# Queries and keys in two rounded-fp32 parts, with even and odd key tiles as pairs of matmuls in two row groups

**Trace summary.** How to read it: one execution, slowest core, us unless ns; L and a number is a source line. 1 busy time by engine, 2 the same in 40 slices (tenths; PEclk the granted TensorE clock), 3 DMA queues, 4 the chain that set the end, 5 groups by cost and what they waited for, 6 DMA issues and landing times. The chain is left out here.

```text
span 2986.1 us, 48554 instructions
## 1 busy us (share of the span) xinstructions
PE 2433.7 (82%) x16539; PEld 1531.8 (51%) x16539; DVE 1616.2 (54%) x3762; ACT 1286.6 (43%) x2743; POOL 643.2 (22%) x1060
## 2 busy tenths in 40 slices
PE   4673888988876199999983869999999999993475
PEld 2341233333335199999972525555555555552453
DVE  4686777776725111111106658677776776732833
ACT  0241655555542033333321625565665655661032
POOL 7451333333323511111110000000000000001443
PEclk6785999999985599999996969999999999996587
DMA  4256544433202423333313762232223223105365
GB/s 116 71 163 130 77 70 66 71 66 66 45 13 58 153 72 103 110 96 102 129 39 131 244 112 34 41 61 42 41 44 62 37 41 53 32 13 127 83 176 192
DMA packets 216508, 252.12 MB, mean 84 GB/s; under 512 B 38844, under 2 KB 166796, under 8 KB 216133
## 3 DMA queue, kind: packets, MB, share of 16 engines
q1 hardware_dynamic: 172614, 168.61, 26.1%
q0 software_dynamic: 19776, 44.22, 4.8%
q10 hardware_dynamic: 23872, 36.19, 3.8%
HBM read 276.06 MB, written 87.74 MB: 122 GB/s over the span
## 5 line engine op out<-in xcount | busy, mean ns | idle before, releaser
L1071 ACT ACTIVATE attn_prob<-attn_ps_scores_and_out 128x512 f32<-128x512 f32 (+3 forms) x1792 | 886.6, 554 | 678.0 <-PE attn_ps_scores_and_out L986 371.0
L771 DVE CUSTOM_DVE_ANT_0 attn_junk<-attn_ps_aux,all_bias_strip 128x1024 bf16<-128x1024 f32 x512 | 612.3, 1223 | 210.4 <-PE attn_ps_aux L754 207.5
L754 PE MATMUL attn_ps_aux<-attn_k_rows,attn_q_rows 96*128 96x512 bf16 (+3 forms) x1792 | 508.6, 372 | 108.4 <-DMA attn_k_rows<-qk_parts 71.1
L986 PE MATMUL attn_ps_scores_and_out<-attn_q_rows,attn_k_rows 122*128 122x512 bf16 (+4 forms) x1792 | 573.9, 363 | 17.9 <-ACT attn_prob L1071 12.8
L771 DVE CUSTOM_DVE_ANT_0 attn_junk<-attn_ps_aux,attn_mask 128x896 bf16<-128x896 f32 (+7 forms) x512 | 362.8, 753 | 111.3 <-PE attn_ps_aux L754 109.4
L993 PE MATMUL attn_ps_scores_and_out<-all_band,all_ident_r 128*128 128x192 f32 (+2 forms) x1280 | 338.8, 360 | 0.0
L754 PEld LDWEIGHTS attn_ps_aux<-attn_k_rows,attn_q_rows 96*128 96x128 bf16 x1792 | 131.4, 99 | 395.2 <-DVE attn_mx L771 202.7
L1606 ACT ACTIVATE experts_hidden<-experts_ps_hidden,kept_b 128x128 f32<-128x128 f32 x568 | 162.7, 368 | 346.9 <-PE experts_ps_hidden L1559 346.9
L993 PEld LDWEIGHTS attn_ps_scores_and_out<-all_band,all_ident_r 128*128 128x128 f32 x1280 | 243.7, 193 | 68.5 <-issue 0.8
L986 PEld LDWEIGHTS attn_ps_scores_and_out<-attn_q_rows,attn_k_rows 122*128 122x128 bf16 (+1 forms) x1792 | 166.5, 98 | 214.9 <-ACT attn_prob L1071 89.5
L1022 PE MATMUL attn_ps_scores_and_out<-attn_prob,attn_v 128*32 128x256 f32 x4096 | 274.1, 385 | 0.7 <-ACT attn_prob L1071 0.7
(11 more groups left out here) (234 smaller groups left out, 2424.8 us busy)
## 6 DMA issues: line engine op xcount, KB each, us to landing
experts_w<-L_ffn_W ACTq DMA_DIRECT2D x142, 1024.0 KB
qk_parts<-proj_part SPq DMA_DIRECT2D x192, 128.0 KB, 2.3
attn_q_rows<-qk_parts SPq DMA_DIRECT2D x192, 128.0 KB, 4.3
attn_k_rows<-qk_parts SPq DMA_DIRECT2D x192, 128.0 KB, 6.8
v_rows<-proj_v_stage SPq DMA_DIRECT2D x16, 1024.0 KB, 4.8
attn_v<-v_rows SPq DMA_DIRECT2D x32, 512.0 KB, 8.3
combine_y_rows<-y_rows SPq DMA_DIRECT2D x24, 512.0 KB, 7.7
experts_x_tile<-x_rows SPq DMA_DIRECT2D x71, 128.5 KB, 2.1
```

What stands on the lines that cost most here:

```text
L754: mm = pe.matmul(cols[:, h, k0:k1], qst[g % G][0:PROD, j + h, qt * P:(qt + 1) * P], kst[g % G][0:PROD, j + h, k0:k1], start=True, stop=True)
L771: ins = dve.tensor_tensor_reduce(junk[:, n % 4, h * w:(h + 1) * w], cols[:, h, 0:w], added, 1.0, NEG, ALU.add, ALU.max, mx[:, g % 2, c + h ...
L986: mm = pe.matmul(bank, kst[g % G][0:KS, j, kt * P:(kt + 1) * P], qst[g % G][0:KS, j, q0:q1], start=True, stop=True)
L1071: act.activation(prob[:, n % PROB_SLOTS, at:512], psS[:, n % S_SLOTS, at:512], ACT.Exp).then_inc(probs_ready, 1)
```

**Old kernel.**

| of the profiled execution | |
|---|---|
| its own time | 2987.82 us |
| span of its profile | 2986.1 us, 48554 instructions |
| PE busy | 2433.7 us (82%), 16539 matmuls |
| PEld busy | 1531.8 us (51%) |
| DVE busy | 1616.2 us (54%) |
| ACT busy | 1286.6 us (43%) |
| POOL busy | 643.2 us (22%) |
| mean granted clock of TensorE | 0.887 |
| DMA | 252.12 MB, mean 84 GB/s |

**Reference program.**

```python
def _L0_attn_ref(x, Wq, Wk, Wv, Wo):
    q, k, v = (proj(Wq), proj(Wk), proj(Wv))        # (B, 16, S, 16), S = 1024
    q = _apply_rope(q, cos, sin)
    k = _apply_rope(k, cos, sin)
    scores = jnp.einsum('bhqd,bhkd->bhqk', q, k) * (1.0 / jnp.sqrt(16.0))
    scores = jnp.where(causal[None, None], scores, -jnp.inf)
    attn = jax.nn.softmax(scores, axis=-1)
    out = jnp.einsum('bhqk,bhkd->bhqd', attn, v)
    return jnp.einsum('bsd,ed->bse', out.transpose(0, 2, 1, 3).reshape(Bv, Sv, 256), Wo)

def _L1_attn_ref(x, Wq, bq, Wk, bk, Wv, bv, Wo, bo, et_gate, is_gate, time_bias):
    scores = jnp.einsum('bhqd,bhkd->bhqk', Q, K) / jnp.sqrt(jnp.float32(hd))
    idx = jnp.clip(pos + TB_LEN // 2, 0, TB_LEN - 1)   # pos = key - query, TB_LEN = 125
    scores = scores + sigmoid(et_gate) * time_bias[idx] + is_gate
    attn = jax.nn.softmax(scores, axis=-1)
    return matmul(attn, V).transpose(0, 2, 1, 3).reshape(Bb, Tt, D) @ Wo.T + bo
```

**Modification.**

- Queries and keys are split into two parts of rounded fp32 (F32R), three products instead of six: 48 rows. With the maximum's two rows that is 50 rows, in the second layer 64 with 14 rows of bias (a step for each key tile that lies later) instead of 24.
- These rows stand twice on the partitions, from 0 and from 64. Keys of even tiles are loaded into the lower half, keys of odd tiles into the upper; queries into both.
- A max job and a score unit become pairs of matmuls, one for each half, written to two banks. A causal max job covers the same number of even and of odd tiles, so for even query tiles one tile of keys more than before, which the mask takes out.
- A score pair needs two of the three banks. A step of the schedule holds two key tiles (8 units).
- Query and key rows have three slots instead of four; the load of a group waits for the group three before it. Bytes per group rise from 12 x 128 KB to 6 x 256 KB and 6 x 128 KB.
- The second layer's bias strip is loaded at the start of its attention, by ScalarE's queue, in blocks of 128 columns.
- In the projection the third part, with its ScalarE copy and VectorE subtraction, falls away; copies and subtractions go in three pieces that sort the key tiles by parity.

```diff
-PARTS_Q = (0, 0, 1, 0, 1, 2)
-PARTS_K = (0, 1, 0, 2, 1, 0)
+PARTS_Q = (0, 0, 1)
+PARTS_K = (0, 1, 0)
 PROD = len(PARTS_Q) * HD
-LATEST = (0.75, 0.85)
+LATEST = (0.85, 0.85)
...
-V_EXTRA, BAND_EXTRA = 480, 300
-UNITS = 4
+V_EXTRA, BAND_EXTRA = 480, 600
+UNITS = 8
 S_SLOTS, PROB_SLOTS = 3, 16
...
+QK_SLOTS = 3
...
-BIAS_ROWS = 3 * KT
+BIAS_ROWS = 2 * (KT - 1)
...
     # project
-        part = [sb(f"part{i}", [P, 2, 2, W], BF16) for i in range(3)]
-        rest = sb("rest", [P, 2, 2, W])
+        part = [sb(f"part{i}", [P, 2, 2, W], F32R) for i in range(2)]
...
-                    act.activation(part[0][:], rot[:] if rope else raw[:, p % 2], ACT.Copy).then_inc(split1, 1)
-
-                def second_part(p):
-                    act.wait_ge(rest_ready, p + 1)
...
-                    act.activation(part[1][:], rest[:], ACT.Copy).then_inc(split2, 1)
+                    for dst, src in zip(pieces_of(part[0], True), pieces_of(rot if rope else raw[:, p % 2])):
+                        act.activation(dst, src, ACT.Copy).then_inc(split1, 1)
...
     # attention
-        qst = [sb(f"q_rows{g}", [P, GH, S], BF16) for g in range(G)]
-        kst = [sb(f"k_rows{g}", [P, GH, S], BF16) for g in range(G)]
+        qst = [sb(f"q_rows{i}", [P, GH, S], F32R) for i in range(QK_SLOTS)]
+        kst = [sb(f"k_rows{i}", [P, GH, KT // 2, P], F32R) for i in range(QK_SLOTS)]
...
         def load_qk(sp, g, sem):
...
+            for par in range(2):
+                for c in range(len(PARTS_Q)):
+                    rows = slice(64 * par + c * HD, 64 * par + (c + 1) * HD)
+                    sp.dma_start(qst[g % QK_SLOTS][rows].bitcast(F32),
+                                 t.q_dram[g // G, PARTS_Q[c], heads].rearrange("h i w -> i h w")).then_inc(sem, 16)
+                    sp.dma_start(kst[g % QK_SLOTS][rows].bitcast(F32).rearrange("p h a w -> p h (a w)"),
+                                 t.k_dram[g // G, PARTS_K[c], par, heads].rearrange("h i w -> i h w")).then_inc(sem, 16)
...
         def job_columns(i, bank):
...
-            w = (qt + 1) * P if causal else S
+            w = (qt // 2 + 1) * P if causal else S // 2
...
         def pe_max(pe, g, i, bank):
...
             for h in range(heads):
-                for k0 in range(0, w, 512):
-                    k1 = min(w, k0 + 512)
-                    mm = pe.matmul(cols[:, h, k0:k1], qst[g % G][0:PROD, j + h, qt * P:(qt + 1) * P],
-                                   kst[g % G][0:PROD, j + h, k0:k1], start=True, stop=True)
+                for par in range(2):
+                    bank_no = par if causal else (par + qt + 1) % 2
+                    mm = pe.matmul(cols[:, bank_no, h * w:(h + 1) * w], q[half_rows(par, PROD), j + h, qt * P:(qt + 1) * P],
+                                   k[half_rows(par, PROD), j + h, 0:w // P, :], start=True, stop=True)
...
-                        if g >= 2:
-                            sp.wait_ge(scores_full, (g - 1) * NU)
-                        load_qk(sp, far, qk_in[far % G])
+                        for par in range(2):
+                            if g:
+                                sp.wait_ge(scores_full[par], g * NU // 2)
+                        load_qk(sp, far, qk_in[far % QK_SLOTS])
...
+            def scores(pe, g, r, a, u):
+
+                step = g * NS + step_no[r, a]
+                n = step * UNITS + 2 * u
+                if n + 1 >= S_SLOTS:
+                    pe.wait_ge(probs_ready, n + 2 - S_SLOTS)
...
+                for par in range(2):
+                    j, q0, q1 = unit(r, 2 * a + par, u)
+                    bank = psS[:, (n + par) % S_SLOTS, 512 - (q1 - q0):512]
+                    done.append(pe.matmul(bank, k[half_rows(par, KS), j, a, :], q[half_rows(par, KS), j, q0:q1],
+                                          start=True, stop=True))
+                    banks.append(bank)
+                for par in range(2):
+                    kt = 2 * a + par
+                    near = near_of(r, kt, u)
+                    if near:
+                        q0, o = unit(r, kt, u)[1], kt * P - 64
                         for i in range(2):
...
+                            done[par] = pe.matmul(banks[par][:, near[0] - q0:near[1] - q0], t.ident_r[:],
+                                                  t.band[i][:, near[0] - o:near[1] - o],
+                                                  start=False, stop=True, skip_group_check=True)
+                    done[par].then_inc(scores_full[par], 1)
```

More of the change, by code:

```diff
@@ L349, in _ @@
[L349 to L353, removed]
+                        dve.wait_ge(col_in, 64)
+                        dve.wait_ge(masks_in, 48)
@@ L505, in _ @@
                         move_x(p + 1)
-                    if p and not rope:
-                        second_part(p - 1)
                     if rope:
@@ L574, in _ @@
                         if p:
-                            dve.wait_ge(rest_ready, p)
+                            dve.wait_ge(rest_ready, PIECES * (p))
                         dve.tensor_tensor(rot[:, :, 0, :], m[0][:], m[1][:], ALU.subtract).then_inc(even_ready, 1)
-                    if p and not rope:
-                        third_part(p - 1)
                     if not rope:
@@ L621, in store_part @@
                 def store_part(s, p):
[L622 to L629, removed]
+                    sp.wait_ge((split1, rest_ready)[s], PIECES * (p + 1))
+                    for par in range(2):
+                        rows = slice(par * FREQ, (par + 1) * FREQ)
+                        sp.dma_start(t.q_dram[p // 2, s, :, rows, p % 2 * W:(p % 2 + 1) * W],
+                                     part[s][:, 0, par, :].bitcast(F32)).then_inc(part_out[s], 16)
+                        by_half = part[s][:, 1, par, :].bitcast(F32).rearrange("p (two c) -> p two c", two=2)
+                        for two in range(2):
+                            sp.dma_start(t.k_dram[p // 2, s, two, :, rows, p % 2 * (W // 2):(p % 2 + 1) * (W // 2)],
+                                         by_half[:, two]).then_inc(part_out[s], 16)
                 def store_v(p):
@@ L707, in attention @@
             rounds = [list(range(KT)) for pair in range(2)]
-        steps = [(r, kt) for r in range(2) for kt in rounds[r]]
+        steps = [(r, a) for r in range(2) for a in range(len(rounds[r]) // 2)]
         NS = len(steps)
@@ L995, in scores @@
-                mm.then_inc(scores_full, 1)
-            def times_v(pe, g, r, kt):
-                n = unit_no(g, r, kt, 0)
-                if causal and crossed(r, kt):
-                    pe.wait_ge(masked, masked_by[g, r, kt])
+                if r < TURNS and a == 0 and u == 0:
+                    pe.wait_ge(m_in[r][g % QK_SLOTS], MAX_IN * qk_times(g))
+                q, k = qst[g % QK_SLOTS], kst[g % QK_SLOTS]
+                banks, done = [], []
+                for par in range(2):
+                    j, q0, q1 = unit(r, 2 * a + par, u)
[3 more added lines that the diff above has]
+                    banks.append(bank)
@@ L1002, in times_v @@
+            def times_v(pe, g, r, a, par):
+                step = g * NS + step_no[r, a]
+                kt = 2 * a + par
+                slot = slot_of(step, par, 0)
+                if causal and crossed(r, a):
+                    pe.wait_ge(masked, masked_by[g, r, a] - 1 + par)
                 else:
-                    pe.wait_ge(probs_ready, n + UNITS)
+                    pe.wait_ge(probs_ready, (step + 1) * UNITS - 1 + par)
                 if kt == 0:
@@ L1056, in _ @@
             def _(act):
+                if not causal:
+                    for i in range(2):
+                        blocks = KT - i
+                        act.dma_start(strip_rows[:, i, 0:blocks * P].rearrange("p (b w) -> p b w", w=P),
+                                      t.strip_blocks(i, blocks)).then_inc(strip_in, 16)
                 def move(g, r):
-                    act.wait_ge(pv_done, g * NS + step_no[r, rounds[r][-1]] + 1)
+                    act.wait_ge(pv_done, 2 * (g * NS + step_no[r, len(rounds[r]) // 2 - 1] + 1))
                     if g >= 2 and r == 0:
@@ L1141, in spread_of @@
                     spread_inverse(pool, spread)
-                for s, (g, r, kt) in enumerate(places):
-                    if crossed(r, kt):
-                        for u in range(UNITS):
-                            clear_above(s * UNITS + u, kt)
-                    if g and s % NS == FOLD_AT[layer]:
+                for s, (g, r, a) in enumerate(places):
+                    for i in range(UNITS if crossed(r, a) else 0):
+                        clear_above(s, i, a)
+                    if g and s % NS == FOLD_AT:
                         fold_of(g - 1)
-                    if g and s % NS == STORE_AT[layer]:
+                    if g and s % NS == STORE_AT:
                         store_of(g - 1)
-                    if g and s % NS == SPREAD_AT[layer]:
+                    if g and s % NS == SPREAD_AT:
```

362 lines of the change are left out of this document (192 added, 170 removed).

**Effect.** New time over old: 1.184, so slower.

The changed kernel takes 3533.61 us (median of 4 runs, 3528.2 to 3559.17) beside 2989.21 us of the kernel before: ratio 1.184, 95% interval 1.178 to 1.190. It is slower by 544 us, where a gain of 200 was forecast.

A forecast was written before the change was run, and what follows sets the result against it. TensorE was taken to bound the second attention, busy 99.91 of 100 us at full clock. From 2990 us, gains of 155 (second attention), 40 (first) and 5 (projections) gave 2790 us, range 2715 to 2885.

The forecast's parts named there:

- TensorE sets the pace of the second attention: Second attention: TensorE busy 99.91 of 100 us, so less matmul work saves 49 us a group, 155 us in all.
- A pair in two row groups costs 0.22 to 0.27 us instead of 0.43.: Maximum and score matmuls, second attention: 64 overlapping pairs a group, weight load included, save 10 to 13 us a group.
- Scores need two of three banks: Score banks, second attention: ScalarE keeps one score of reserve instead of two; no separate time given.
- The larger loads should hide behind a group.: Query and key loads: more bytes and one slot fewer should hide behind a group's 35 to 49 us.
- The first attention gains 2.5 us a group.: First layer's attention: pairs spare TensorE about 6 us, wider maxima cost VectorE some 2.5; 40 us gained in all.
- The projections: Projections: one of three parts falls away but a third more bytes are stored; 5 us gained.
- Slower only if the row groups do not overlap, about 3050 us.: Rival, both attentions: pairs stay at 0.43 us, longer weight loads and scarcer banks add 2 us a group; slower 0.10.

The follow-up runs named there:

- the two that combine edits: Changed kernel with first-layer maxima earlier and inversion one step later: with the loads also cut 3409.2 us, with its real loads 3481.05 us.

**Why the prediction was wrong.**

The main cause of the measured outcome is that TensorE, whose work was made smaller, was granted a lower clock and stood idle more. Two terms of about equal size hold the loss of 544 us:

- The clock. Its mean fell from 0.98 to 0.68 in the first layer's attention and from 1.00 to 0.88 in the second's. By the trace, 399 and 258 us of TensorE's matmuls ran at 1.2 GHz instead of 2.4, before the change 24 us and none. Rows at either level (two pairs 1.15 us against 0.66, 16 products with V 1.86 against 1.01) put 43 to 46% of that down to the clock: an estimate of about 280 us.
- TensorE's waits. Its idle time in the two stretches grew from 71 to 222 us and from 8 to 131 us, 273 us in all.

The second attention also starts 49 us later, and about 55 us less work at full clock comes off. The stretches themselves grew from 574 to 844 us and from 927 to 1156 us. Taking each stretch times its clock would put 259 and 139 us down to the clock, but it shrinks the waits as well, so it is an upper bound. All this is an account and not an experiment: no run could set the clock by itself, and waits and clock may feed each other. The other runs bear it out in the second attention only: the eight changed kernels without added work for TensorE take 1063 us at clock 0.94, 1082 to 1087 at 0.92 or 0.93, and 1135 to 1214 at 0.88 to 0.90. In the first attention the clock does not order them: 750 to 856 us at 0.60 to 0.72, with 823 us at 0.66 and 851 at 0.65.

Point by point:

1. **"TensorE sets the pace of the second attention, so fewer microseconds of it shorten the group."** Right for the kernel before: it was busy 919 of 927 us. The step that failed is the silent one behind it, that its clock stays at 1.00 and that it stays fed when its work is made smaller. Nothing in the sum had a term for the clock, and none for waits of TensorE.

2. **"A pair in two row groups costs 0.22 to 0.27 us instead of 0.43."** The overlap is there and complete, but the price has a fixed part that the forecast lacked: at full clock a pair alone costs 0.43 us, no less than two of the old matmuls, two in succession 0.66, three 0.90. A score issued by itself in the new form also costs 0.42. In the second attention 368 pairs stand alone, 269 runs hold two and 34 hold three; that makes 0.36 us a pair, so 64 pairs save about 4 us a group and not 10 to 13, and bias matmuls that follow a pair take part of it back (0.63 us for four, where two took 0.24). The record ties the 0.20 us to entering a run of half-row matmuls: the bias matmuls, of the same type on all rows, cost nothing like it between scores in the kernel before. At half clock a pair within two costs 0.55 to 0.60 us, more than two of the old matmuls at full clock.

3. **"Scores need two of three banks, which leaves ScalarE less reserve."** Named, and priced too low, but small. The kernel before with its scores issued in twos took 3061 us instead of 2994: 47 us more in the second attention, 22 in the first, at almost unchanged clock. In the changed kernel TensorE waits 84 us for ScalarE in the second attention, where it waited 0.7. Letting each matmul of a pair wait for its own bank brought that to 21 us, but the stretch gave back only 21 us and the whole kernel 26, about the spread of its executions.

4. **"The larger loads should hide behind a group."** Wrong. Queries and keys come in bursts of 2.4 MB a group, about 20 us at a DMA share near 1.0. With the loads cut to 64 columns from the fourth group on, the kernel took 3350 instead of 3534 us. One way the bursts harm: the small transfer that folds the softmax sums lands late and VectorE stands before the next maxima, 155 us in the first attention against 40 before. Moving the inversion one step later gave back 72 us, all in the second attention, where TensorE's waits for the maxima fell from 38.0 to 3.3 us; in the first it made new waits.

5. **"The first attention gains 2.5 us a group."** It lost 17. Its idle time alone grew by 150 us, over 9 us a group, so even without the clock the gain was not there. The projections did not matter: the first attention's first exponential starts at 299 us against 300 before.

6. **Not in the sum at all:** the second attention starts 49 us later. Over its first 95 us the DMA share is 1.02 at 121 GB/s, about 11.5 MB, where the kernel before moved some 6.8 MB in 46 us at 147 GB/s. That is read from the two traces alone; no run isolated it.

7. **"Slower only if the row groups do not overlap, about 3050 us."** They did overlap, and it was slower by far more. The rival that came true, a lower clock and a TensorE that waits, was missing; the chance of 0.10 for slower went to another.

**Why did the clock fall?** That stays open; what the runs show is this.

- Long waits lower it, but do not explain it. In the second attention the four changed kernels with waits of TensorE for the maxima of 4.4 to 4.6 us have 0.88 to 0.90. The four in which no wait is over 1.3 us (loads cut, inversion later, and the two that combine edits) have 0.92 to 0.94, where the kernel before has 1.00 with waits up to 1.2 us. In the first attention, with the loads cut, TensorE stands still for over 1 us 17 times, 44 us in all, at clock 0.72; in the kernel before 20 times, 35 us in all, at 0.98. With the maxima earlier, the loads cut and the inversion later, the clock fell once at a wait of 4.68 us and once after 12 us without a wait longer than 0.77 us, while the kernel before kept 1.00 through an idle of 2.62 us. The Trainium skill, "TensorE: Matmul & The Clock Gate", section "HAM oscillation — how this bites in real kernels", puts the throttling down to idle gaps between matmuls; these traces agree in part (0.88 to 0.93 when the long waits go), but a rule of gaps alone does not sort them.
- Short waits for ScalarE alone don't explain it either. The kernel before with its scores in twos has 32 us of them in the second attention and keeps 1.00; the changed kernel with its scores one by one has 1.5 us and stays at 0.88, beside 50 us of waits for the maxima. No run took both kinds of wait away at once, so this rival stands.
- More work: with every maximum pair issued twice the clock was 0.73 and 0.93. In the second attention the long waits shrank as well, so the work itself is not shown to have raised it.
- What every changed kernel shares, and neither kernel with the high clock has, are the new matmuls, 48 to 64 rows of rounded fp32 where 96 to 122 rows of bf16 were; but they also share the three slots and the steps of two key tiles. It was not tried to give the same schedule full rows, or the kernel before the new type alone.

**What to carry to other kernels.**

A change that makes TensorE's work smaller in a kernel that it paces must be priced at both clocks and with the waits that appear when it no longer sets the pace. Afterwards, read for each stretch how long TensorE was idle and how much of its work ran at the lower clock. Here 0.07 us or less saved on each of 1920 pairs was paid with about 280 us of lower clock and 273 us of waits. Pairs of half-row matmuls are cheap in runs and dear alone, so count the runs and not the pairs. A burst of loads is judged by what small, urgent transfers run beside it and by who waits for them in order, not by whether its bytes fit in the group's time.

**What the runs showed of the hardware.**

- Two matmuls of 512 columns in rounded fp32, one on rows 0 to 63 and one on 64 to 127, start within 10 ns of each other and run fully side by side. From their start to other work a pair alone takes 0.43 us at full clock, two pairs 0.66, three 0.90: 0.23 us a pair and about 0.20 us for each run of pairs. The Trainium skill, "TensorEngine Tiling (Array Packing)", section "Key Properties", has different tiles executing matmuls in parallel; the trace agrees.
- A single half-row matmul of 512 columns by itself costs 0.42 us, where a bf16 one on 96 to 122 rows cost 0.22.
- The granted clock fell to 0.50 within 12 us in which no wait of TensorE was longer than 0.77 us, and held 1.00 across an idle of 2.62 us in the kernel before. A wait of 4.68 us went with a fall to 0.50.
- More work can be nearly free while TensorE waits and its clock is low: in the second attention 512 pairs more, about 118 us at full clock, lengthened the stretch by 26 us; its clock was 0.93 instead of 0.88.
